# Attention scores from q and k parts stacked in 96 rows, in two matmul passes instead of four

## The edit

The high and low parts of q and k are stacked in the rows of one operand by DMA: for two heads, 32 rows each of q high, q low and q high against k high, k high and k low, 96 rows in all, with zeros where a head meets the other's columns. One matmul then gives what three gave, and the mask is the second pass. A unit is now two heads (308 columns), so a group has sixteen units. The turned chunks go in three parts (4, 3, 3) through two banks instead of three, and the bank set free becomes a second bank for the small products. The next group's q is made at units 0 to 6 (4 to 10 in the first group) instead of at the last. The loops over groups are written out. The spreading of k by VectorE, ScalarE and GpSimd is gone; GpSimd clears `k_rows` at the start.

```diff
-HEADS = [(0, 3), (3, 3), (6, 2)]
+NS, NT = 4, 3
+NH = HH // NS
+KROWS = 3 * NH * HD
-CHUNKS = [(0, 4), (4, 4), (8, 2)]
+CHUNKS = [(0, 4), (4, 3), (7, 3)]
-UNITS = STEPS * NB
+UNITS, TURNS = STEPS * NS, STEPS * NT
-PV_FIRST, PV_SECOND = 11, 5
+PV_FIRST, PV_SECOND = 15, 6
-S_BANKS, T_BANKS = 3, 3
+S_BANKS, T_BANKS = 3, 2
-        pv_bank, misc_bank = ps("products_pv"), ps("misc")
+        pv_bank, misc = ps("products_pv"), [ps("misc_0"), ps("misc_1")]
...
+            nc.gpsimd.memset(k_rows[:, :, :, :, :], 0.0).then_inc(k_zero, 1)
...
+                def stack_k():
+                    sp.wait_ge(k_zero, 1)
+                    sp.wait_ge(k_hi_ready, 1)
+                    for part, k in enumerate((k_hi, k_hi, k_lo)):
+                        if part == 2:
+                            sp.wait_ge(k_ready, 2)
+                        for i in range(NS):
+                            for a in range(NH):
+                                r, p0 = (part * NH + a) * HD, (i * NH + a) * HD
+                                sp.dma_start(k_rows[r:r + HD, i, a],
+                                             k[p0:p0 + HD].bitcast(FP32)).then_inc(k_in, 16)
+                def stack_q(g):
+                    sp.wait_ge(q_his, g + 1)
+                    for part, q in ((0, q_hi), (2, q_hi), (1, q_lo)):
+                        if part == 1:
+                            sp.wait_ge(m_free, q_use(g) + 2)
+                        for i in range(NS):
+                            n = NH * HD
+                            sp.dma_start(q_rows[part * n:(part + 1) * n, g % 2, i], q[i * n:(i + 1) * n].bitcast(FP32)).then_inc(q_in, 16)
+                stack_k()
                 sp.wait_ge(v_added, 2)
                 blocks_of_v(0)
                 ...
+                for g in range(GROUPS - 1):
+                    if g >= 2:
+                        store_y2(g - 2)
+                    stack_q(g + 1)
...
-            def scores(g, b, par, u):
+            def scores(g, u):
                 n, i, hf, j = unit(u)
-                mm(out, qh, kh, start=True, stop=False)
-                mm(out, qh, kl, start=False, stop=False)
-                mm(out, ql, kh, start=False, stop=False)
-                mm(out, ident_r[:, :], mask_big[:, bass.ds(g * GT + j, 1), :].to_broadcast([P, nh, KV]), start=False, stop=True)\
+                out = s_bank[(g * UNITS + u) % S_BANKS][:, 0:NH * KV]
+                mm(out, q_rows[:, g % 2, i, hf, j * P:(j + 1) * P].bitcast(FP32R), k_rows[:, i, :, g // BG, hf, :].bitcast(FP32R), start=True, stop=False)
+                mm(out, ident_r[:, :], mask_big[:, g * GT + j:g * GT + j + 1, :].to_broadcast([P, NH, KV]), start=False, stop=True)\
                     .then_inc(s_full, 1)
...
             def turn(g, v):
-                pe.wait_ge(s_free, g * UNITS + v + (2 if i < NB - 1 else 1) + S_BANKS)
-                pe.wait_ge(t_free[i], g * STEPS + (v - i) // NB + 1)
+                pe.wait_ge(s_free, step * NS + i + 2 + S_BANKS)
+                pe.wait_ge(t_free[(i + 1) % NT], step + (2 if i == 2 else 1))
...
+            def body(g):
+                more = g < GROUPS - 1
+                pe.wait_ge(q_in, (g + 1) * (Q_DMAS * 16))
                 for u in range(UNITS):
+                    scores(g, u)
+                    if u == early(g) and more:
+                        pe.wait_ge(y1_ready, g + 2)
+                        y_turned(use_of(g, "y1"), y1)
+                    if u == early(g) + 4 and more:
+                        q_product(use_of(g, "q"))
...
+            pe.wait_ge(k_in, K_DMAS * 16)
             pe.wait_ge(mask_ready, 1)
-            body(0, 0, 0, 0, 0, True)
-            body(1, 0, 0, 1, 1, True)
-            with pe.Fori(1, GROUPS // 2 - 1) as i:
-                body(i * 2, (i * 2) // BG, (i * 2 - 1) // BG, 0, 2, True)
-                body(i * 2 + 1, (i * 2 + 1) // BG, (i * 2) // BG, 1, 2, True)
-            body(GROUPS - 2, B - 1, B - 1, 0, 2, True)
-            body(GROUPS - 1, B - 1, B - 1, 1, 2, False)
+            for g in range(GROUPS):
+                body(g)
...
-            act.wait_ge(k_ready, 2)
-            act.wait_ge(consts, 3)
-            kb_low(0, 0)
+            for part, q in ((0, q_hi), (2, q_hi), (1, q_lo)):
+                if part == 0:
+                    act.wait_ge(q_his, 1)
+                if part == 1:
+                    act.wait_ge(m_free, q_use(0) + 2)
+                for i in range(NS):
+                    n = NH * HD
+                    act.dma_start(q_rows[part * n:(part + 1) * n, 0, i], q[i * n:(i + 1) * n].bitcast(FP32)).then_inc(q_in, 16)
```

More of the change, by code:

```diff
@@ L281, in build @@
         mask_ready = sem("mask_ready")
-        kb_ready = [[sem(f"kb_ready_{b}{hf}") for hf in range(HALVES)] for b in range(B)]
+        k_zero = sem("k_zero")
+        k_in = sem("k_in")
+        q_in = sem("q_in")
         tanh_ready = sem("tanh_ready")
@@ L294, in build @@
         t_full = sem("t_full")
-        t_free = [sem(f"t_free_{i}") for i in range(T_BANKS)]
+        t_free = [sem(f"t_free_{i}") for i in range(NT)]
         pv_done = sem("pv_done")
@@ L343, in build, with misc_of, misc_frees, use_of @@
         block = ctx.enter_context(nc.Block())
-        x_bank, y_bank, h_bank = t_bank[0], (pv_bank, t_bank[1]), (*s_bank, t_bank[2])
+        x_bank, y_bank, h_bank = t_bank[0], (pv_bank, t_bank[1]), (*s_bank, misc[1])
         M_ALL = 5 * GROUPS
[L351 to L361, removed]
-            return (n, i) + divmod(n, GT)
+        M_ALONE = M_ALL - 5
+        def misc_of(use):
+            return misc[use % 2 if use < M_ALONE else 0]
+        def misc_frees(use):
+            return max(use, 1) if use < M_ALONE else use + 1
+        def use_of(g, what):
+            if g < 2:
+                return 2 * g + 2 + ("y1", "q", "out").index(what)
+            if g == GROUPS - 1:
+                return 5 * g - 3 + ("y2", "router", "out").index(what)
+            return 5 * g - 3 + ("y1", "q", "y2", "router", "out").index(what)
+        def his_of(g, what):
+            if g < 2:
+                return g + 2
+            return 2 * g + (1 if what == "y2" and g < GROUPS - 1 else 0)
+        def early(g):
+            return 4 if g == 0 else 0
+        def q_use(g):
+            return use_of(g - 1, "q") if g else 1
+        def unit(u):
+            n, i = divmod(u, NS)
+            return (n, i) + divmod(n, GT)
+        def turn_unit(v):
+            n, i = divmod(v % TURNS, NT)
+            return (n, i) + divmod(n, GT)
+        def late(u):
+            n, i = divmod(u, NS)
+            return (n - 1) * NT + i if i < NT else None
         def rows(c0, m):
@@ L423, in load_v, with store_y2 @@
                     sp.dma_start(vs[:, hf], vx[b, hf].rearrange("(c p) f -> p c f", p=P)).then_inc(ld_v[hf], 16)
[L425 to L428, removed]
+                def store_y2(g):
+                    sp.wait_ge(y2_ready, g + 1)
+                    sp.dma_start(x_rows[g * GN:(g + 1) * GN, :].rearrange("(t p) d -> p t d", p=P), y2[:, :, :]).then_inc(rows_stored, 16)
                 for hf in range(HALVES):
@@ L525, in _ @@
             nc.gpsimd.memset(ident[:, :], 0.0).then_inc(c_pool, 1)
-            nc.gpsimd.memset(head_rows[:, :], 1.0).then_inc(c_pool, 1)
             nc.gpsimd.memset(neg_half[:, :], -0.5).then_inc(c_pool, 1)
             pool.sem_inc(s_free, S_BANKS)
-            pool.sem_inc(t_full, UNITS - NB + 1)
-            for i in range(T_BANKS):
+            pool.sem_inc(t_full, TURNS - NT + 1)
+            for i in range(NT):
                 pool.sem_inc(t_free[i], 1)
@@ L567, in power @@
                 nc.gpsimd.tensor_tensor(rstd[:, :], veps[:, :], neg_half[:, :], ALU.pow).then_inc(rstd_ready, 1)
[L570 to L578, removed]
+            with pool.Fori(0, 2 * GROUPS) as n:
                 power(n)
@@ L645, in _ @@
             for k in range(KC):
-                bank = (t_bank[2], t_bank[0])[k]
+                bank = (misc[1], t_bank[0])[k]
                 for b in range(B):
@@ L758, in router_logits @@
                         for i, y in enumerate((y2t_hi, y2t_lo)):
-                            last = mm(misc_bank[:, j * 2 * NE:(j + 1) * 2 * NE], y[:, k, j * P:(j + 1) * P],
+                            last = mm(misc_of(use)[:, j * 2 * NE:(j + 1) * 2 * NE], y[:, k, j * P:(j + 1) * P],
                                       wr_parts[:, k].rearrange("p a e -> p (a e)"), start=k == 0 and i == 0, stop=k == KC - 1 and i == 1)
                 last.then_inc(m_full, 1)
-            def body(g, b, b_before, par, before, more):
-                base = m_base(g, before)
-                pe.wait_ge(q_first, g + 1)
+            def body(g):
+                more = g < GROUPS - 1
+                pe.wait_ge(q_in, (g + 1) * (Q_DMAS * 16))
@@ L768, in body @@
                 for u in range(UNITS):
[L769 to L777, removed]
-                        pe.wait_ge(y2_ready, g - 1)
-                        y_turned(base, y2)
@@ L780, in body @@
```

(155 more changed lines are left out.)

177 lines of the change are left out of this document (69 added, 108 removed).

## The program it belongs to

```python
x = x + tanh(g_xattn) * xattn(layernorm(x), ctx, ctx, mask)      # x: 2 x 1024 x 256
x = x + tanh(g_ffn) * ffn(layernorm(x))                          # shared + top 2 of 8 experts

def xattn(q, k, v, mask):
    qp, kp, vp = (heads(a @ W.T + b) for a, W, b in ...)         # 16 heads, 16 wide
    scores = einsum('bhqd,bhkd->bhqk', qp, kp) / sqrt(256)
    scores = where(mask == 1, -inf, scores)                      # 1024 x 154 for each head
    return einsum('bhqk,bhkd->bhqd', softmax(scores), vp)
```

## Where the time went without the edit

| | |
|---|---|
| median of 3 runs | 605.08 us (601.63 to 605.1) |
| the profiled execution, its time and span | 604.63 us, 602.4 us |
| busy in the span: TensorE, VectorE, ScalarE | 558.8, 486.4, 379.1 us |
| granted TensorE clock, mean | 0.981 |
| first matmul of the scores starts | 23.93 us |
| last q copied out for group 7 (last of 16 copies) | 187.9 us |
| last of eight copies of the v products | 218.0 us |

### Its profile

The page is one execution under the profiler, slowest core; times in us unless marked ns, Lnnn a source line. Parts: engine busy times, 40 slices in busy tenths (PEclk is TensorE's granted clock), DMA queues, the critical chain, the costliest instruction groups (busy, mean ns, idle before and its releaser), DMA issues.

```text
span 602.4 us, 14085 instructions
## 1 busy us (share of the span) xinstructions
PE 558.8 (93%) x4557; PEld 515.8 (86%) x4557; DVE 486.4 (81%) x1062; ACT 379.1 (63%) x1143; POOL 159.9 (27%) x186
## 2 busy tenths in 40 slices
PE   4979899998998988899999999999999999999993
PEld 3667677676776768889999999999999999999993
DVE  2687777767687688967899988998998998999588
ACT  2468777687787861214767766776776776777230
POOL 2211000000010003002245554553554554452100
PEclk9889999999999998999999999999999999999998
DMA  7662000052000011071567757757667767861462
GB/s 196 209 187 79 19 1 20 1 165 96 0 18 19 19 36 37 18 273 43 158 213 232 253 182 243 247 195 231 217 216 223 230 235 196 235 223 37 134 207 96
DMA packets 68263, 84.95 MB, mean 141 GB/s; under 512 B 10182, under 2 KB 59206, under 8 KB 68102
## 3 DMA queue, kind: packets, MB, share of 16 engines
q1 hardware_dynamic: 63813, 74.30, 38.3%
q0 software_dynamic: 4416, 10.24, 6.0%
HBM read 73.19 MB, written 13.16 MB: 143 GB/s over the span
## 4 chain that ended last, share of the span: by engine, by line
PE 57%; issue 30%; DVE 10%; POOL 1%; SPq 1%; DMA 1%; ACT 0%; POOLq 0%; ACTq 0%; DVEq 0%
PE scores L845 20%; PE products_pv L859 13%; PE turned L859 13%; PE turned L845 7%; PE turned L831 2%; DVE X L1535 2%; DVE ht_lo L1335 1%; DMA gate_f<-in_g_ffn_dram 1%; DVE row_hot L1442 1%; POOL kb L575 1%; DVE ht_hi L1329 1%; PE misc L906 1%; PE turned L688 1%; DVE negmax L1144 0%; DVE pj_lo L1314 0%
## 5 line engine op out<-in xcount | busy, mean ns | idle before, releaser
L954 ACT ACTIVATE prob<-scores,negmax 128x154 f32<-128x154 f32 x256 | 96.9, 396 | 41.1 <-DVE negmax L1144 38.3
L1047 ACT ACTIVATE h_f<-scores,b_now 128x256 f32<-128x256 f32 x186 | 78.0, 471 | 61.8 <-PE scores L845 42.9
L845 PE MATMUL scores<-rows_turned_hi,fc_hi 128*128 128x256 f32 x372 | 105.7, 284 | 0.0
L845 PE MATMUL scores<-rows_turned_hi,fc_lo 128*128 128x256 f32 x372 | 105.4, 283 | 0.0
L845 PE MATMUL scores<-rows_turned_lo,fc_hi 128*128 128x256 f32 x372 | 105.4, 283 | 0.0
L984 ACT ACTIVATE pj_hi<-raw_pj 128x512 fp32r<-128x512 f32 x100 | 60.2, 628 | 62.9 <-PE turned L859 62.9
L1335 DVE TENSOR_TENSOR ht_lo<-h_f,ht_hi 128x512 fp32r<-128x512 f32 x124 | 85.5, 690 | 3.4
L1144 DVE TENSOR_REDUCE negmax<-scores 128x3 f32<-128x462 f32 (+1 forms) x96 | 55.2, 581 | 31.9 <-PE scores L708 31.0
L859 PE MATMUL products_pv<-pj_hi,ht_hi 128*128 128x256 f32 x248 | 71.9, 290 | 2.5 <-DVE ht_lo L1335 2.5
L845 PEld LDWEIGHTS scores<-rows_turned_hi,fc_lo 128*128 128x128 f32 x372 | 72.0, 194 | 0.0
L600 POOL DMA_INDIRECT rows<-x_rows,src_row x46 | 49.9, 1085 | 78.9 <-issue 48.7
(11 more groups left out here) (189 smaller groups left out, 1490.9 us busy)
## 6 DMA issues: line engine op xcount, KB each, us to landing
raw_pj<-in_L_ffn_Wproj_dram SPq DMA_DIRECT2D x46, 512.0 KB, 5.0
raw_fc<-in_L_ffn_Wfc_dram SPq DMA_DIRECT2D x23, 1024.0 KB, 5.0
v_blocks<-zeros SPq DMA_DIRECT2D x4, 640.0 KB, 7.5
vs<-v_blocks SPq DMA_DIRECT2D x4, 640.0 KB, 5.0
z_of_choice<-z_rows SPq DMA_DIRECT2D x4, 640.0 KB, 7.7
X<-in_x_dram SPq DMA_DIRECT2D x8, 256.0 KB, 5.3
x_rows<-y SPq DMA_DIRECT2D x8, 256.0 KB, 2.2
raw_fc<-in_L_ffn_Wfc_s_dram SPq DMA_DIRECT2D x2, 1024.0 KB, 6.1
```

The costliest lines, as they stand in the source:

```text
L845: last = mm(h_bank[p][:, c * BN:(c + 1) * BN], w[:, k, hid], xx[:, k, :], start=k == 0 and i == 0, stop=k == KC - 1 and i == 2)
L954: last = A(prob[:, n, h * KV:(h + 1) * KV], s_bank[u % S_BANKS][:, (h - h0) * KV:(h - h0 + 1) * KV], ACT.Exp, bias=negmax[:, par, j, hf, h ...
L1047: last = A(h_f[:, p, c, :], h_bank[p][:, c * BN:(c + 1) * BN], ACT.Gelu_apprx_tanh, bias=b1_now[:, par, 2 * p + c:2 * p + c + 1])
```

## Measured

Slower: a run takes 2.3% more time than it did.

The changed kernel is slower: 616.77 us in the median of four runs (614.91 to 620.82) against 605.09 us (601.63 to 605.64, four runs of the kernel before). The ratio, estimated from all the runs, is 1.0226, with a 95% interval of 1.0186 to 1.0266; the two medians alone give 1.019. The profiled execution took 616.69 us, its span is 614.9 us and the mean granted clock 0.940 (it was 0.981).

What follows compares the result with a forecast made beforehand. TensorE's queue was taken as nearest to the bound, with ScalarE the bound after the change. 605 us less 23 in the groups plus 13 at the start gave 595; predicted 594 us, 580 to 606 with 8 chances in 10.

Steps and rivals of the forecast that it cites:

- The loss at the start: Before group 1: k's transfers and the queue behind them delay the first scores and group 1, giving back about 13 us.
- the gain: Attention groups: fewer score passes bring a group to some 20 us, 3.3 us off each of seven full groups, 23 us.
- First step that failed: SyncE's queue at the start: 24 k transfers at 0.4 to 0.55 us, 10 us; first scores slip from 23.9 to 32 us.
- Second step: SyncE's chain for v slips 8 us to about 53 us, then q's twelve transfers, 5 us; group 1 not before about 60 us.
- Third step: Scores of a full group: TensorE falls from 8.6 to 4.5 us, 4.1 us less, making the group 3.3 us shorter.
- the prediction's losing case: Attention groups: two turned banks and in-order waits keep a group at 22.5 us; 4 us won, 13 lost, 614 us.

## Afterwards

### Why the prediction was wrong

The forecast was 594 us, faster; the kernel took 616.8 us against 605.1, slower by about 2%. Its sum was 23 us won in the groups and 13 us lost at the start. Measured were 10.7 us won in the groups, 20.6 us lost at the start, and 2.6 us lost in the expert stage, which the prediction had left as it was. The loss at the start was there as described and was mis-sized; the gain was counted on an engine whose work did not set the length of a group.

**The main cause: the operands of the scores now come by small transfers, issued one behind the other, and the groups at the start wait for them.** By the start of group 1 the changed kernel has lost 20.6 us (67.86 us against 47.28). 13.6 us of it are the first scores, at 37.51 us instead of 23.93: SyncE issues 24 transfers for k in 15.2 us, and TensorE stands idle for 12.95 us before them. The other 7.0 us are in group 0: the q of group 1 was being made at 53.46 us, but SyncE had the stores of v and the bias loads ahead of it until 58.4 us, needed 7.9 us for the twelve transfers of q, and the first matmul that reads them came at 67.86. Two runs show that this is the cause. With 11 of k's transfers issued by GpSimd, and nothing else changed, group 1 started 4.4 us earlier and the kernel took 613.9 us; with the q of group 1 issued ahead of v's last stores as well, group 1 started 8.2 us earlier and the time was 609.4 us, 7.4 us less than the changed kernel's. The other 12.4 us of the late start are still there in the second of these runs.

**First step that failed: the price of an issue.** The prediction took 10 us for k's 24 transfers, the low end of the 0.4 to 0.55 us an issue that it quoted from other transfers; these took 0.63 us each, 15.2 us. They also began at 20.83 us and not at 19.6. The first scores were put at 32 us and came at 37.5. The Trainium skill says ("DMA: Bandwidth & Descriptors", section "Issuing engines are not separate DMA queues") that transfers from all engines run on the same DMA engines and interleave, so that issuing from several saves only the time to initiate them, which is usually small beside the transfer. The first part agrees with this case: with GpSimd issuing beside SyncE and ScalarE, k's transfers took 6 us to land instead of 2.5. For one transfer the second agrees as well, 0.63 us against 2.5; but 24 issues in a row made 15.2 us.

**Second step: what stands in the queue behind the first delay.** The prediction had SyncE's chain slip by 8 us to 53 us and group 1 start at 60. The chain slipped by 13 us to 58.4, as VectorE does the work that it waits for behind the first maxima; the twelve transfers took 7.9 us and not 5; and group 1 started at 67.9, against 47.3 before (the prediction had 46.5). The loss at the start was 20.6 us where 13 had been taken. Group 1 then took 22.6 us at a clock of 0.79, where it had taken 21.9; with the q of group 1 issued ahead of v's last stores it took 21.3 at 0.92.

**Third step, and the wrong one in kind: what the passes are worth in a group.** The prediction called TensorE's queue nearest to the bound, and counted 3.3 us a group, 23 us in all, for the 4.1 us of TensorE's work saved (it took a full group at 23 us; a middle group of the kernel before took 24.1 to 24.5). Groups 1 to 6 gained 8.5 us together, all of it in groups 2 to 5, and the last one 2.2. Two runs show that TensorE's work did not set a middle group's length. In the kernel before, with two of four passes left out, groups 2 to 5 took 23.4 to 26.8 us (24.1 to 24.5 with all four), at a granted clock of 0.81 to 0.93 instead of 1.00. That the freed time was given back in stretches at 1.2 GHz fits this run, but is argued and not shown. In the changed kernel, with 4.5 us of dummy passes put back into each group, the clock was 1.00 and these groups took 22.7 us against 21.5 to 22.2: the two passes are worth 0.5 to 1.2 us a group. That is still below the 24.1 to 24.5 us of the kernel before, which had as many passes: most of what a group gained came from its new arrangement (the early q, the second small bank, finer units, no loops, not taken apart), not from the passes. So a busy share of 21 in 23 us was no proof of a bound. Matmuls are counted there to their modelled ends, which overlap (a pass that takes 0.20 us stands there with 0.37), and waits between the engines filled the rest.

One wait shows where the arrangement helped: that of ScalarE's exponentials for VectorE's maxima. In the kernel before it was (who waited for whom, us in total, times, longest; from 93.4 to 190.1 us, four groups):

```profile
ACT prob L954 <- DVE negmax L1144: 21.5, 24, 1.7
```

In four groups it was 21.8 us with two passes left out of the kernel before, 8.9 us in the changed kernel, and 12.6 us in the changed kernel with the dummy passes. So it follows the arrangement more than the number of passes.

What a middle group of the changed kernel waits for is spread out (the same columns; from 90.5 to 177.7 us, four groups):

```profile
...
ACT prob L975 <- DVE negmax L1153: 8.9, 18, 1.0
DVE negmax L1153 <- PE scores L750: 8.0, 12, 1.3
PE turned L764 <- ACT pt L989: 4.9, 10, 0.8
...
PEld turned L764 <- ACT prob L975: 4.6, 5, 1.0
```

None of these is worth more than 2.3 us a group; all three engines wait for one another in turn. The wait of the transposes for a copied bank is there, as the prediction's losing case had it, at 1.2 us a group. Which of these waits would have to go for a shorter group was not tried.

**The losing case that was named** (two turned banks and in-order waits keep a group at 22.5 us) had 614 us, near the measured 617, but by another sum: 4 us won in the groups and 13 us lost at the start. The groups gained 10.7 us, and the loss by group 1 was 20.6 us, so that the number came near is luck.

**What stays open.** The expert stage, which the change does not touch, took 386.9 us instead of 384.3. 200 us of it hold 1719 matmuls instead of 1734, and all six traces with the new layout of the memories show 1718 or 1719. The matmuls of the second layer follow one another more slowly, whether they change between its two banks (116.0 ns against 113.5) or stay in one (115.6 against 113.7); those of the first layer do not (117.7 in both). Moving one of these banks back to its old place did not help (616.1 us, 1719 matmuls). The new places of the operands in SBUF were not tried.

### What to carry to other kernels

When operands are stacked by DMA, count the transfers, multiply by the issue time of a like transfer in one queue, and lay the result against the point at which the first consumer needs them: in the steady state it hides, in the first two rounds it does not. Look also at what else stands in that queue, since a wait in it holds up everything behind. Before crediting work taken off an engine that looks full, check by a padded or a thinned run that its work, and not the waits between engines, sets the period; work taken off TensorE can go along with a lower granted clock, as in one run here, and then win nothing.

### What the runs showed of the hardware that was not expected

- A transfer of 16 rows of 2,464 bytes took 0.63 us of SyncE's queue, and one of 32 rows 0.62 to 0.63 (5.03 us for eight); issued by GpSimd one of k took 0.48 us (3.83 us for eight). The block stores of v and the two bias loads took 0.35 to 0.56 us in the trace of the kernel before.
- With GpSimd issuing a part of k's transfers beside SyncE and ScalarE, the median landing of k's transfers of 38.5 KB went from 2.0 or 2.5 us to 5.3 to 6.0 us.
- Less TensorE work a group, in the kernel before, gave a lower clock in groups 2 to 5, 0.81 to 0.93 where it was 1.00, and no shorter groups on the whole; in the changed kernel groups at 0.92 were as short as those at 1.00.
- After 11.6 us of matmuls without a pause the clock was at its upper level (1.00, 2.4 GHz). TensorE was then busy for 3.1 us in the 8 us from 36 to 44 us, and the clock was 0.54 in the second half of these and 0.50 (1.2 GHz) behind them.
